# Each stage turns the first group of the next, with products of TensorE that nothing reads at the stage ends

**Profiler page.** How to read it: one execution, slowest core, us unless ns; L and a number is a source line. 1 busy time by engine, 2 the same in 40 slices (tenths; PEclk the granted TensorE clock), 3 DMA queues, 4 the chain that set the end, 5 groups by cost and what they waited for, 6 DMA issues and landing times. The chain is left out here.

```text
span 3657.2 us, 99395 instructions
## 1 busy us (share of the span) xinstructions
PE 3428.6 (94%) x43362; PEld 2802.3 (77%) x43362; DVE 2463.9 (67%) x4857; ACT 2013.7 (55%) x3448; POOL 1253.6 (34%) x932
## 2 busy tenths in 40 slices
PE   5999899998999898999999899999999989999898
PEld 4888788887887455888888777788888867777776
DVE  5987555554666799666666656666666667776676
ACT  2545455554665786555555444455555555555554
POOL 1222233334553333222222223322222225545554
PEclk9999999998999999999999999999999989999999
DMA  2000000001000000000000000100000000000000
GB/s 103 11 11 10 2 1 1 1 1 35 15 15 8 7 1 6 6 7 7 9 7 9 15 17 1 43 7 8 7 7 9 7 2 1 12 6 6 7 6 12
DMA packets 15466, 40.64 MB, mean 11 GB/s; under 512 B 3227, under 2 KB 4827, under 8 KB 14138
## 3 DMA queue, kind: packets, MB, share of 16 engines
q1 hardware_dynamic: 15034, 34.29, 3.1%
HBM read 30.09 MB, written 4.19 MB: 9 GB/s over the span
## 5 line engine op out<-in xcount | busy, mean ns | idle before, releaser
L649 ACT ACTIVATE projL<-bank 128x512 f32<-128x512 f32 (+1 forms) x640 | 371.9, 602 | 650.5 <-PE bank L229 634.7
L456 POOL TENSOR_TENSOR probL<-probL,invL 128x1024 f32<-128x1024 f32 x160 | 304.6, 1904 | 1187.9 <-DVE invL L736 1187.9
L1610 POOL TENSOR_TENSOR h_loM<-hM,h_hiM 126x512 fp32r<-126x512 f32 x224 | 290.0, 1295 | 311.5 <-ACT h_hiM L1739 308.8
L542 PEld LDWEIGHTS bank<-valuesL,probTL 64*64 64x64 f32 x10240 | 280.7, 134 | 69.4 <-issue 54.9
L542 PE MATMUL bank<-valuesL,probTL 64*64 64x128 f32 x10240 | 319.7, 274 | 13.0 <-ACT probTL L659 13.0
L725 DVE TENSOR_REDUCE neg_maxL<-bank 128x16 f32<-128x1024 f32 x160 | 195.9, 1225 | 184.9 <-PE bank L561 152.6
L1306 PEld LDWEIGHTS bank<-w2T,hM 128*128 128x128 f32 x2304 | 277.2, 192 | 36.7 <-ACT hM L1362 21.7
L1306 PE MATMUL bank<-w2T,hM 128*128 128x128 f32 x2304 | 283.3, 276 | 14.7 <-ACT hM L1362 14.7
L740 DVE COPY valuesL<-bank 128x512 f32<-128x512 f32 x320 | 213.6, 679 | 119.5 <-PE bank L229 113.8
L1362 ACT ACTIVATE hM<-bank,ahead_scales 128x512 f32<-128x512 f32 x288 | 184.2, 685 | 195.8 <-PE bank L229 195.6
L733 DVE TENSOR_REDUCE totalL<-probL 128x16 f32<-128x1024 f32 x160 | 194.8, 1217 | 126.8 <-ACT probL L664 126.6
(11 more groups left out here) (297 smaller groups left out, 9003.8 us busy)
## 6 DMA issues: line engine op xcount, KB each, us to landing
ct0L<-in_ctxP SPq DMA_DIRECT2D x24, 192.0 KB, 2.4
ct1L<-in_ctxP SPq DMA_DIRECT2D x24, 192.0 KB, 2.4
x<-in_x SPq DMA_DIRECT2D x4, 1024.0 KB, 8.8
out<-x SPq DMA_DIRECT2D x8, 512.0 KB, 2.6
nct<-in_ctxP SPq DMA_DIRECT2D x16, 192.0 KB, 2.4
ahead_second<-in_L0w SPq DMA_DIRECT2D x2, 1152.0 KB, 11.5
ahead_second<-in_L3gate SPq DMA_DIRECT2D x1, 882.0 KB
ahead_second<-in_L3up SPq DMA_DIRECT2D x1, 882.0 KB
```

Of the source, the lines that this page charges most:

```text
L456: nc.gpsimd.tensor_tensor(segments(prob[:, slot, :]), segments(prob[:, slot, :]), per_segment(inv[:, slot, :]), ALU.mult).then_inc(prob_re ...
L542: last = nc.tensor.matmul(o_bank[b * SEQ:(b + 1) * SEQ, t, u * D:(u + 1) * D], probT[t * SEQ:(t + 1) * SEQ, 2 * s + u, b * SEQ:(b + 1) * SEQ],
L649: nc.scalar.activation(proj[:, u, :], rot.bank(step, f"P{u}")[0:rows, :], ACT.Copy, scale=scale if paired and u % 2 == 0 else 1.0).then_in ...
L1610: nc.gpsimd.tensor_tensor(h_lo[:, a % SLOTS, :], h[:, a % 3, :], h_hi[:, a % SLOTS, :].bitcast(F32), ALU.subtract).then_inc(lo_ready, 1)
```

**Timings so far.**

| what | value |
|---|---|
| median of 3 runs | 3660.9 us (3655.3 to 3662.48) |
| profiled execution: own time, span | 3659.06 us, 3657.2 us |
| TensorE matmul, busy | 3428.6 us (94%) |
| TensorE weight load, busy | 2802.3 us (77%) |
| VectorE, ScalarE, GpSimd, busy | 67%, 55%, 34% |
| mean granted clock of TensorE | 0.973 |

**Computes.**

```python
def kernel(x, ctx_768, ...):          # x is (128, 64, 128); the tokens are normed before each stage
    x = x + _L0_xattn_ref(_layernorm(x), ctx_768, ...)   # 8 heads of 128
    x = x + _L0_ffn_ref(_layernorm(x), ...)              # own layer norm inside; ternary weights, 1 shared + best 1 of 8 experts
    x = x + _L1_xattn_ref(_layernorm(x), ctx_768, ...)   # 16 heads of 8, biases
    x = x + _L1_ffn_ref(_layernorm(x), ...)              # piecewise linear gelu, rounded to 2**-8
    x = x + _L2_xattn_ref(_layernorm(x), ctx_768, ...)   # 16 heads of 64
    x = x + _L2_ffn_ref(_layernorm(x), ...)              # low rank argmax chooses rows of w1 and w2
    x = x + _L3_xattn_ref(_layernorm(x), ctx_768, ...)   # 16 heads of 64
    x = x + _L3_ffn_ref(_layernorm(x), ...)              # softmax router, top 2 of 8 gated experts + shared
    return x
```

**Change tried.**

`load_stream` is gone: the first attention loads the first quarter of x, then its weights, then the rest of x, and takes the statistics of the other 12 groups among its first steps. Towards its end a stage computes the scales of the first eight tiles of the next one; in its last group it normalises, turns and (where it is wanted) splits the first group of the next, in place of a group of padding. The scales of all tiles are computed during a stage's first group. Small weights of several stages are loaded one or more stages earlier. At the end of a stage TensorE multiplies a tile by itself 15 to 18 times into a bank that nothing reads (`keep_warm`), and a wide attention also 14 times ahead of its last probabilities. In the last stage ScalarE copies the previous output ahead of the silu of step 4, the exponentials move from step 3 to 4, and the routing runs in three pieces instead of four. In the first feed-forward the transposed weights are copied out by ScalarE and VectorE side by side.

```diff
+def first_group_given(pe, xh_ready, groups, xt_done, xT_ready, xT_split=None):
+    pe.sem_inc(xh_ready, groups)
+    pe.sem_inc(xt_done, 1)
+    pe.sem_inc(xT_ready, 1)
+    if xT_split is not None:
+        pe.sem_inc(xT_split, 2)
+
+def split_for_next(nc, dve, c, xT_ready, split_done):
+    dve.wait_ge(xT_ready, NG + 1)
+    nc.vector.tensor_copy(c.xT_hi[0][:, :], c.xT[0][:, :]).then_inc(split_done, 1)
+    dve.wait_ge(split_done, 1)
+    nc.vector.tensor_tensor(c.xT_lo[0][:, :], c.xT[0][:, :], c.xT_hi[0][:, :].bitcast(F32), ALU.subtract)\
+        .then_inc(split_done, 1)
+    dve.wait_ge(split_done, 2)
+
+def keep_warm(nc, c, bank, times):
+    for _ in range(times):
+        nc.tensor.matmul(bank, c.xT_hi[1][:, 0:P], c.xT_hi[1][:, :], start=True, stop=True)
 ...
-def load_stream(c):
 ...
 # wide_attention (L0 is not paired; L2 and L3 are)
+        next_scales = TokenScales(c, f"AN{tag}", sb, sem, (0, 2 * G), twice=tag == "L0")
 ...
                 if not paired:
+                    load_x(0)
+                    sp.dma_start(c.ident[:, :], dram["ident"]).then_inc(ident_in, 16)
                     for dst, name in ((wv[:, :, :], "wv"), (wo[:, :, :], "wo"), (wq[:, :, :], "wq"), (wk[:, :, :], "wk")):
                         sp.dma_start(dst, dram[tag + name]).then_inc(w_in, 16)
 ...
                 if tag == "L0":
+                    for q in range(1, 4):
+                        load_x(q)
                     c.ahead.load_ternary(sp)
+                    c.ahead.load_small(sp)
+                    c.ahead.load_narrow(sp)
 ...
+                if paired:
+                    first_group_given(pe, xh_ready, 1, xt_done, xT_ready, xT_split)
 ...
                     if n == NS - 1:
                         pe.wait_ge(T_kept, 2 * n + 4)
+                        keep_warm(nc, c, rot.bank(step, "T0"), 14)
 ...
+                keep_warm(nc, c, rot.bank(NS + 1, "T0"), 15)
 ...
                 straight(group)
-                exponentials(NS - 1, 1)
                 for n in (NS - 2, NS - 1):
+                    if n == NS - 1:
+                        exponentials(NS - 1, 1)
                     for half in range(2):
                         keep_probs(n, half, (n + 2) % (2 * Q))
 ...
-                scales.compute(dve)
-                normalise_group(nc, dve, c, 0, xh_ready, xt_done)
+                if not paired:
+                    stats_of_loaded(0, 4)
+                    for scale_step in first_scales.steps(dve):
+                        scale_step()
+                    normalise_group(nc, dve, c, 0, xh_ready, xt_done)
+                scale_steps = scales.steps(dve)
 ...
+                        if not paired and m < 4:
+                            stats_of_loaded(4 + 3 * m, 7 + 3 * m)
+                        if not paired and m in (3, 5):
+                            scale_steps.pop(0)()
+                        if m >= next_at and (m - next_at) % 2 == 0 and next_steps:
+                            next_steps.pop(0)()
 ...
 # narrow_attention
-                transpose_group(nc, pe, c, xt_bank, 0, xh_ready, xt_done)
+                first_group_given(pe, xh_ready, 2, xt_done, xT_ready, xT_split)
 ...
+                keep_warm(nc, c, t_bank[0][:, :], 5)
                 turn_output(NG - 1)
                 project_out(NG - 1)
+                keep_warm(nc, c, t_bank[0][:, :], 15)
 ...
-                scales.roots(act)
-                act.wait_ge(scales.ready, 1)
-                scale_group(nc, c, 0, xh_ready)
-                keep_transposed(nc, act, c, xt_bank, 0, 0, xt_done, xT_ready)
-                scale_group(nc, c, 1, xh_ready)
 ...
 # the class behind ternary_moe; piecewise_ffn and masked_ffn end in the same way, with 15
+                first_group_given(pe, xh_ready, 1, xt_done, xT_ready, xT_split)
                 prepare_pe(pe)
-                transpose_group(nc, pe, c, xr_bank, 0, xh_ready, xt_done)
 ...
+                keep_warm(nc, c, c.bank[0], 18)
 ...
 # gated_moe (L3), ScalarE
+                        if n == LAG and i > 0:
+                            keep_output(i - 1)
                         if a > 1:
                             silu_of(a)
                         if a > 0:
                             high_part(a - 1)
                         if n == 1 and i + 1 < NG:
                             keep_transposed(nc, act, c, bank, i + 1, (i + 1) % 2, xt_done, xT_ready)
-                        if n == 4 and i > 0:
-                            keep_output(i - 1)
-                        if n == 3 and i + 1 < NG:
+                        if n == 4 and i + 1 < NG:
                             exponents(i + 1)
 ...
 # gated_moe (L3), VectorE
-                        if n == 5 and i + 1 < NG:
+                        if n == 6 and i + 1 < NG:
                             dve.wait_ge(e_ready, i + 2)
-                        if n in (5, 7, 9, 11) and i + 1 < NG:
-                            for _ in range(min(5, len(steps))):
+                        if n in (6, 8, 10) and i + 1 < NG:
+                            for _ in range(min(7, len(steps))):
                                 steps.pop(0)()
-                            if n == 11:
+                            if n == 10:
                                 ch.close()
-                        if n == 6 and i > 0:
+                        if n == 7 and i > 0:
                             add_output(i - 1)
 ...
-        load_stream(c)
```

More of the change, by code:

```diff
@@ L88, in __init__, with cols @@
         self.natural = [second[:, m * 2304:(m + 1) * 2304].rearrange("p (n f) -> p n f", f=P) for m in range(2)]
+        small = ctx.enter_context(nc.sbuf_tensor("ahead_small", [P, 27], F32))
+        self.order, self.affine, self.router0, self.router3 = small[:, 0:8], small[:, 8:10], small[:, 10:18], small[:, 18:27]
+        taken_cols = [4608]
+        def cols(n, rows=P):
+            taken_cols[0] += n
+            return second[0:rows, taken_cols[0] - n:taken_cols[0]]
+        self.narrow = {n: cols(w, rows) for n, w, rows in (
+            ("wq", P, D), ("wk", P, CTX), ("wv", P, CTX), ("wo", D, P), ("bq", 1, P), ("bk", 1, P), ("bv", P, P),
+            ("bo", D, P), ("mask", 4, P))}
+        taken_cols[0] = 0
+        self.piecewise = {"w1": cols(512), "b1": cols(4), "w2": cols(512).rearrange("p (n d) -> p n d", d=D), "b2": cols(D)}
+        self.masked = {"m1": cols(64), "m2": cols(512, 65), "w1": cols(512),
+                       "w2": cols(512).rearrange("p (n d) -> p n d", d=D), "b2": cols(D)}
+        self.before64 = cols(P)
         self.gate = second[:, 0:1764].rearrange("p (n f) -> p n f", f=126)
@@ L96, in load_attention, with load_small, load_narrow, load_piecewise @@
             sp.dma_start(dst, self.dram[tag + name]).then_inc(loaded, 16)
+    def load_small(self, sp):
+        for dst, name in ((self.order, "first8"), (self.affine, "L0affine"), (self.router0, "L0router"),
+                          (self.router3, "L3router")):
+            sp.dma_start(dst, self.dram[name]).then_inc(self.small_in, 16)
+    def load_narrow(self, sp):
+        for name, dst in self.narrow.items():
+            sp.dma_start(dst, self.dram["L1" + name]).then_inc(self.narrow_in, 16)
+    def load_piecewise(self, sp):
+        for name, dst in self.piecewise.items():
+            sp.dma_start(dst, self.dram["L1" + name]).then_inc(self.piecewise_in, 16)
+    def load_masked(self, sp):
+        for name, dst in self.masked.items():
+            sp.dma_start(dst, self.dram["L2" + name]).then_inc(self.masked_in, 16)
+        sp.dma_start(self.before64, self.dram["before64"]).then_inc(self.masked_in, 16)
     def load_ternary(self, sp):
@@ L291, with __init__, root, steps @@
-class TokenScales:
[L295 to L308, removed]
+class TokenScales:
+    def __init__(self, c, tag, sb, sem, tiles=(0, NT), twice=False):
+        self.c, self.twice, self.tiles = c, twice, slice(*tiles)
+        self.first = sb(f"first_rstd{tag}", [P, tiles[1] - tiles[0]]) if twice else None
+        self.sums_ready, self.root_ready, self.chain = (sem(f"{n}{tag}") for n in ("var_eps_ready", "root_ready", "scales_chain"))
+        self.ready = sem(f"scales_ready{tag}")
+    def root(self, act, n=0):
+        act.wait_ge(self.sums_ready, n + 1)
+        self.c.nc.scalar.activation(self.c.root[:, self.tiles], self.c.var_eps[:, self.tiles], ACT.Sqrt)\
+            .then_inc(self.root_ready, 1)
+    def steps(self, dve):
@@ L309, in compute @@
         c, vector = self.c, self.c.nc.vector
-        r = c.rstd[:, 0:NT]
+        r, var, root, newton = (a[:, self.tiles] for a in (c.rstd, c.var_eps, c.root, c.newton))
+        variance = c.stats[:, self.tiles, 1]
         count = [0]
@@ L317, in link, with sums @@
             dve.wait_ge(self.chain, count[0])
[L319 to L327, removed]
-            dve.wait_ge(self.root_ready, n + 1)
[L329 to L334, removed]
+        def sums():
+            vector.tensor_scalar(var, variance, EPS, None, ALU.add).then_inc(self.sums_ready, 1)
```

(178 more changed lines are left out.)

190 lines of the change are left out of this document (66 added, 124 removed).

**Effect.** The edit saved 2.5% of the run time.

The changed kernel takes 3567.32 us (median of 4 runs, 3565.56 to 3569.02) against 3660.89 us before: a ratio of 0.9747, 95% interval 0.973 to 0.9764, or 93.6 us less. The profiled span fell from 3657.2 to 3563.7 us, and the mean granted clock of TensorE rose from 0.973 to 0.986.

The account below looks back on a forecast made before the run. The prediction took TensorE to bound the kernel, so its idle time was to be cut: 22 + 55 + 33 = 110 us less, giving 3551 us, 8 times in 10 between 3510 and 3600 us.

Parts of the forecast that it names:

- 22 at the start: Start of the kernel: weights behind a quarter of x bring the first projection near 23 us; 25 us less, 3 given back.
- 55 at the seven stage ends: Seven stage ends: shorter waits, work behind them and a clock that doesn't fall, together 55 us.
- 33 in the last stage: Last stage: new order removes the causes of TensorE's waits for output copy and gates; 33 of 56 us counted.
- 23 of the 56 us of waits: Last stage: the part not counted as gain, since later exponentials and longer routing pieces would hold up some silu steps.
- 27 us for the waits for normalised groups: Stage ends: six large and small waits lose about 27 us; about 4.1 us of each end stays.
- 20 for scales, turning, copying, splitting and weights behind them: Stage ends: this work behind the waits for normalised groups loses perhaps 20 us more.
- 8 for a clock that doesn't fall: Seven stage starts: unread products fill idle time anyway, and the clock they keep gives perhaps 8 us.
- 3 us were set against it: Start: 3 us of the 25 us gain given back for statistics that now sit in the first steps.
- The way to a slower end: Unread products outlast stage tails, moved work stalls the last stage, ends gain little: about 3675 us; slower had chance 0.02.

**Why the prediction was right in its sum, and wrong in where it comes from.**

The forecast was 110 us less, as the sum of 22 at the start, 55 at the seven stage ends and 33 in the last stage; 93.6 us were measured. The direction and the size were right. The three terms were not: traced, they are 14.6, 18.4 and 60.5 us. That the sum came so near is luck: the last stage gave 27.5 us more than forecast, the stage ends 36.6 and the start 7.4 less.

**The last stage (33 forecast, 60.5 measured) is the main cause.** In the kernel before with only this stage's new order, the time fell by 61.4 us, from 3667.7 to 3606.26 us. The mechanism was named rightly: TensorE waited for the copy of the previous group's output, which stood on ScalarE behind the exponentials and their table loads. ScalarE's timeline before:

```profile
3098.78 1.28 ACT L1726 ACT_TABLE_LOAD   x1
3100.21 0.23 ACT L1726 ACTIVATE eM<-shiftedM 128x32 f32<-128x32 f32 x1
3100.35 0.20 ACT L1727 ACTIVATE eM<-logitsM 128x4 f32<-128x4 f32 x1
3100.57 1.28 ACT L1733 ACT_TABLE_LOAD   x1
3101.86 0.60 ACT L1733 ACTIVATE siluM<-bank 126x512 f32<-126x512 f32 x1
3102.35 0.62 ACT L1739 ACTIVATE h_hiM<-hM 126x512 fp32r<-126x512 f32 x1
3102.87 0.59 ACT L1754 ACTIVATE yTM<-bank 128x512 f32<-128x512 f32 x1
```

and after:

```profile
3097.75 0.60 ACT L1845 ACTIVATE yTM<-bank 128x512 f32<-128x512 f32 x1 [0.51 <-PE bank L1769]
3098.45 0.60 ACT L1824 ACTIVATE siluM<-bank 126x512 f32<-126x512 f32 x1
3099.29 0.64 ACT L1830 ACTIVATE h_hiM<-hM 126x512 fp32r<-126x512 f32 x1 [0.25 <-DVE hM L1966]
3099.95 1.28 ACT L1817 ACT_TABLE_LOAD   x1
```

These rows are the exponentials for the next group's routing (L1726, L1727) with a table load on either side, then silu, high part and copy (L1754). Two switches of the table cost 2.56 us a group, and before they lay between the down products and the copy that frees their bank. The Trainium skill (ScalarE: Activation LUTs, "What ACT_TABLE_LOAD costs") gives about 1283 ns for the load itself, and this trace agrees with 1.28 us; the further drain that the section adds to each switch doesn't show here, as the first exponential starts 0.15 us behind the end of its load.

What failed is the size, in two ways. First, the sum took the waits (37.3 and 19.1 us) at their face value, but a wait also lowered the clock behind it. Windows of the kernel before, ahead of the end of one wait for the copy and behind it (length, busy times of the engines, granted clock, DMA):

```profile
3099.90:3103.50 3.60, 1.00 (x5) 0.44 (x3) 1.80 (x4) 3.39 (x7) 1.68 (x3) 1.00 0.00 0
3103.50:3106.90 3.40, 3.38 (x8) 2.70 (x9) 0.46 (x1) 0.42 (x1) 0.82 (x1) 0.50 0.00 0
3106.90:3110.30 3.40, 3.40 (x18) 2.77 (x18) 2.60 (x7) 1.29 (x3) 2.54 (x2) 1.00 0.00 0
```

and the timeline of TensorE at the same place:

```profile
3103.51 0.79 PE L1675 MATMUL bank<-h_hiM,down_hi_M 126*128 126x512 f32 x1 [2.61 <-ACT yTM L1754]
3104.11 0.63 PE L1676 MATMUL bank<-h_hiM,down_lo_M 126*128 126x512 f32 x1
3104.53 0.63 PE L1677 MATMUL bank<-h_loM,down_hi_M 126*128 126x512 f32 x1
...
3108.15 0.39 PE L1676 MATMUL bank<-h_hiM,down_lo_M 126*128 126x512 f32 x1
```

After 2.61 us without work TensorE is granted half its clock (1.2 for 2.4 GHz) for 3.4 us: its products start 0.43 us apart in place of 0.23, which costs another 1.6 us. Second, 23 of the 56 us of waits were given back on the guess that later exponentials and longer pieces of routing would hold up other steps. They do so only a little: in the group read, the new waits are 0.31 and 0.58 us, and over the stage they are 12.8 us. Per group that makes 2.61 for the copy, 1.31 for the gates and 1.6 for the clock, less 0.9: 4.6 us, and a typical group fell by 40.73 - 36.16 = 4.57 us. With the copy alone moved, the kernel before gained 51.7 us and its clock stayed whole; with the exponentials and the routing alone moved, 57.2 us. Each frees the copy of the exponentials, so the two overlap.

**The stage ends (55 forecast, 18.4 measured).** The forecast was 27 us for the waits for normalised groups, 20 for scales, turning, copying, splitting and weights behind them, and 8 for a clock that doesn't fall. (The 27 don't follow from their own terms: the 45.5 us of waits less six times 4.1 us are 20.9.) The waits are gone, but the seven ends, counted from the last turn of groups that both kernels have in a stage to the third turn of the next, gained only 25.1 us in all (553.6 to 528.5), and 6.7 us were given back in later groups. Part of the 25.1 us comes from the unread products: without them the ends took 535.3 us in place of 528.5. So the groups turned ahead, the weights loaded ahead and the scales moved brought about 18 us of the 47 counted for them, because other things stand in the place of the waits. Where a stage needs nothing but its first group, much is gained: into the third feed-forward, from the attention's last small products to the first of the new stage, 15.84 us (2090.94 to 2106.78) became 8.36 (2065.55 to 2073.91). The two rows before:

```profile
2090.94 1.98 PE L542 MATMUL bank<-valuesL,probTL 64*64 64x128 f32 x64 [0.69 <-ACT probTL L659]
...
2106.78 1.94 PE L2196 MATMUL bank<-xT,m 128*64 128x512 f32 x2 [0.78 <-ACT xT L208]
```

Where weights are made first, it depends on what else was waited for. Into the third attention, where the kernel before also waited for its normalised group, 18.57 us (1450.99 to 1469.56) became 12.75 (1431.04 to 1443.79). Into the fourth attention little is gained: the fold of the weights by 32 small products fills the gap in both kernels. Timeline of TensorE after, there:

```profile
2323.43 1.16 PE L2325 MATMUL bank<-ahead_second,chosenT 128*128 128x128 f32 x8 [0.18 <-POOL chosenT L2267]
2324.35 3.66 PE L282 MATMUL bank<-xT_hi 128*128 128x512 f32 x15
2330.42 6.30 PE L541 MATMUL bank<-ahead_first 64*96 64x128 f32 x32 [2.42 <-issue]
2336.66 0.79 PE L288 MATMUL bank<-xT_hi,wq_hiL 128*128 128x512 f32 x1
2337.25 0.63 PE L290 MATMUL bank<-xT_hi,wq_loL 128*128 128x512 f32 x1
2337.68 0.63 PE L291 MATMUL bank<-xT_lo,wq_hiL 128*128 128x512 f32 x1
```

From the last product of the old stage to the first projection it is 13.23 us (2323.43 to 2336.66) against 14.29 before (2355.10 to 2369.39). In the first feed-forward the gain at the gap is given back: its whole stage end, 81.0 us before, takes 80.6. The scales of all tiles are now computed during its first group, where ScalarE loads a table seven times in place of three. Computing the next stage's first scales costs too: 1.3 to 1.4 us in one of the last groups of three stages and 2.6 us in the second feed-forward, where ScalarE switches its table for the root. With smaller differences it makes 6.7 us over the six stages between, and it was left out of the sum. These two causes were read from the traces and not tested by a run.

The unread products were counted at 8 us, and without them the changed kernel took 9.1 us more on one chip (3572.75 against 3563.67; the intervals of the two ratios overlap). They don't always keep the clock: in the rows above the first projections of the stage start 0.43 us apart, behind 15 unread products, 2.42 us of idle time and the fold. In a second trace of the same kernel, with 2.45 us of idle time there, the fold and the projections ran at full speed, the projections 0.23 us apart, and the 13.23 us were 11.41:

```profile
2329.27 3.70 PE L541 MATMUL bank<-ahead_first 64*96 64x128 f32 x32 [2.45 <-issue]
...
2333.97 0.39 PE L290 MATMUL bank<-xT_hi,wq_loL 128*128 128x512 f32 x1
2334.20 0.40 PE L291 MATMUL bank<-xT_lo,wq_hiL 128*128 128x512 f32 x1
```

What they do is shorten the time at half clock. An estimate from the mean granted clock (0.982 without, 0.988 with, on that chip): 2 x 0.018 x 3568.8 = 128 us became 2 x 0.012 x 3557.3 = 85 us. The Trainium skill (TensorE: Matmul & The Clock Gate, "The HAM clock gate") has it that the throttled clock is the default and activity releases it; the windows of the last stage above agree with it: 0.50 behind the wait, and 1.00 again after products had run back to back.

**The start (22 forecast, 14.6 measured).** The first projection came at 22.07 us, where 23 was forecast. But 3 us were set against it for the statistics of the other 12 groups, and the first attention grew by 11.3 us from its first turn to its 17th. Windows before, from the second turn to the fifth:

```profile
59.90:124.00 64.10, 63.37 (x909) 51.54 (x910) 52.09 (x86) 33.38 (x58) 16.51 (x10) 1.00 0.04 11
```

and after:

```profile
34.90:106.20 71.30, 65.16 (x909) 52.68 (x910) 65.35 (x194) 36.12 (x61) 16.96 (x10) 0.98 0.04 10
```

VectorE, the third of the busy times, has 13.3 us more to do in those three groups and is then busy for 65.35 of 71.30 us; the groups take 7.2 us longer with the same 909 matmuls. TensorE's waits there rose from 0.6 to 6.2 us; the profile names VectorE for 2.3 of them and nothing for 3.3, and the granted clock was 0.98 in place of 1.00. Near the end, two groups in which the scales of the next stage are computed take 22.9 us in place of 21.5 each, 2.8 us together. VectorE's share of the whole span (67%) hid that a stretch of a few groups had little room for the work moved into it. That this is the cause was read from the traces; no run took the statistics out.

The way to a slower end, in which the unread products outlast the stage ends and the moved exponentials stall the last stage, occurred only in small part. In the profiled run the unread products end 0.4 to 1.3 us behind VectorE's last instruction at five of the seven stage ends, 3.6 us in sum, and the barrier waits for them; so they don't merely fill time that is idle anyway, as the prediction had it. From the last stage's third group on, the new waits are 0.6 us each at most.

**What to carry to other kernels.**

A short wait that returns in every group of a stage can be worth more than the long waits at the stage borders: here the order of copy, silu and exponentials on ScalarE, with the routing a step later on VectorE, gave 61 of 94 us, and seven stage borders 25 in the traces. Count such a wait with the clock behind it, from the durations of the products that follow it, and don't put what frees a bank behind a table switch. Where work is moved into the first groups of a stage, judge the room by the busy time of the engine in those groups and not by its share of the span.

**What was not expected of the hardware.**

A wait of 2.61 us in a group of 40.7 us was enough to bring half the clock for 3.4 us around its end or just behind it: twelve of the fourteen such waits of the last stage were followed by it. With waits of 1.07 us (exponentials and routing moved) or 1.52 us (copy moved) in the group the clock stayed at 1.00. And 15 unread products ahead of an idle time of 2.4 us were no sure way to a whole clock at the next stage's start: into the fourth attention it fell in one execution (2.42 us of idle time) and not in another (2.45 us).
